# Value products of the first attention in 256-column matmuls, with a newly planned order

**Profiler page.** How to read it: one execution, slowest core, us unless ns; L and a number is a source line. 1 busy time by engine, 2 the same in 40 slices (tenths; PEclk the granted TensorE clock), 3 DMA queues, 4 the chain that set the end, 5 groups by cost and what they waited for, 6 DMA issues and landing times.

```text
span 1214.9 us, 40994 instructions
## 1 busy us (share of the span) xinstructions
PE 1170.2 (96%) x15424; PEld 904.0 (74%) x15424; DVE 1033.3 (85%) x3938; ACT 995.4 (82%) x3096; POOL 969.5 (80%) x957
## 2 busy tenths in 40 slices
PE   8999999999999999999999999999999999999885
PEld 7777777787777777887777877778777878786653
DVE  6798798889988899789889898888898888978883
ACT  6797988888877989897888888879889798976772
POOL 2778797779875898698968698876897789888983
PEclk9999999999999999999999999999999999999998
DMA  6001010001010101010100101010010010001010
GB/s 218 18 12 25 11 39 13 17 19 23 21 27 16 29 22 22 18 24 21 23 24 15 28 18 30 16 26 12 21 22 9 20 30 18 21 19 30 14 30 17
DMA packets 31061, 31.49 MB, mean 26 GB/s; under 512 B 12561, under 2 KB 21393, under 8 KB 30737
## 3 DMA queue, kind: packets, MB, share of 16 engines
q1 hardware_dynamic: 30432, 28.08, 9.3%
q10 hardware_dynamic: 432, 0.79, 0.2%
HBM read 9.98 MB, written 2.10 MB: 10 GB/s over the span
## 4 chain that ended last, share of the span: by engine, by line
PE 56%; POOL 24%; DVE 11%; issue 7%; ACT 2%; DMA 0%; POOLq 0%; DVEq 0%; ACTq 0%
PE psum L589 8%; PE psum L616 8%; POOL r L1134 5%; PE psum L602 5%; PE psum L740 4%; POOL rnorm L1151 4%; PE psum L625 3%; PE psum L564 3%; PE psum L689 3%; PE psum L724 3%; PE psum L717 3%; POOL r L1157 3%; POOL b_prob L1164 3%; POOL prob L1114 3%; POOL rnorm L1147 2%
## 5 line engine op out<-in xcount | busy, mean ns | idle before, releaser
L784 ACT ACTIVATE prob<-prob,negmax 128x512 f32<-128x512 f32 (+3 forms) x512 | 285.6, 561 | 14.3 <-DVE negmax L922 12.5
L922 DVE CUSTOM_DVE_ANT_0 prob<-psum,causal 128x512 f32<-128x512 f32 (+3 forms) x512 | 231.1, 483 | 5.6 <-PE psum L589 4.8
L1114 POOL TENSOR_SCALAR prob<-prob,rowinv 128x384 f32<-128x384 f32 (+1 forms) x256 | 161.1, 642 | 63.1 <-DVE rowinv L928 62.8
L839 ACT ACTIVATE b_prob<-b_prob,b_negmax 128x128 f32<-128x128 f32 x512 | 200.3, 397 | 2.3 <-DVE b_negmax L995 2.1
L1134 POOL TENSOR_TENSOR r<-r 128x512 f32<-128x512 f32 x128 | 162.6, 1274 | 24.5 <-DVE r L961 24.1
L589 PE MATMUL psum<-k_t,q_t 64*128 64x384 f32 (+3 forms) x1024 | 177.1, 451 | 1.2 <-DVE prob_t L934 0.7
L616 PE MATMUL psum<-prob_t,v 128*64 128x128 f32 x2560 | 164.7, 276 | 0.9 <-issue 0.6
L616 PEld LDWEIGHTS psum<-prob_t,v 128*64 128x64 f32 x2560 | 137.6, 137 | 29.5 <-issue 16.9
L995 DVE CUSTOM_DVE_ANT_0 b_prob<-psum,band,rnorm 128x128 f32<-128x128 f32 x512 | 147.6, 347 | 8.1 <-PE psum L689 7.0
L1164 POOL TENSOR_TENSOR b_prob<-b_prob,b_rowinv 128x1024 f32<-128x1024 f32 x64 | 121.6, 1899 | 29.5 <-DVE b_rowinv L1015 29.4
L1117 POOL TENSOR_TENSOR prob<-prob,rowinv 128x512 f32<-128x512 f32 x96 | 97.9, 1044 | 47.6 <-DVE rowinv L928 47.5
(11 more groups left out here) (101 smaller groups left out, 2836.8 us busy)
## 6 DMA issues: line engine op xcount, KB each, us to landing
vb_mid<-vb SPq DMA_DIRECT2D x112, 128.0 KB, 2.3
x_t<-in_x_t SPq DMA_DIRECT2D x8, 256.0 KB, 2.8
x_n<-in_x SPq DMA_DIRECT2D x8, 256.0 KB, 3.0
out<-x SPq DMA_DIRECT2D x16, 128.0 KB, 1.8
x<-x SPq DMA_DIRECT2D x64, 31.8 KB
wqkv<-in_wqkv SPq DMA_DIRECT2D x1, 1536.0 KB, 11.3
x<-x SPq DMA_DIRECT2D x48, 0.2 KB
w<-in_w SPq DMA_DIRECT2D x1, 682.0 KB, 13.0
```

The lines of the kernel that those rows point to most:

```text
L784: last = af(pr, pr, ACT.Exp, bias=negmax[:, k % 4, o:o + 1], scale=-1.0, accum_out=rowsum[:, k % 4, o:o + 1])
L839: last = af(pr, pr, ACT.Exp, bias=b_negmax[:, a, o:o + 1], scale=-1.0, accum_out=b_rowsum[:, a, o:o + 1])
L922: vec.tensor_tensor_reduce(prob[:, k % PROBS, h, p * K:(p + 1) * K], bank[:, p * K:(p + 1) * K], causal[:, S - K:S], -E ** -0.5, 3.0e38, A ...
L1114: last = gp.tensor_scalar(pr, pr, rowinv[:, k % 4, h:h + 1], 1.0, ALU.mult, ALU.mult)
```

**Starting point.**

| | us |
|---|---|
| median of 3 runs | 1214.71 |
| lowest, highest | 1214.54, 1214.90 |
| profiled execution, its own time | 1216.7 |
| span of the profiled execution | 1214.9 |
| TensorE busy | 1170.2 (96%) |
| VectorE busy | 1033.3 (85%) |
| ScalarE busy | 995.4 (82%) |
| GpSimd busy | 969.5 (80%) |

**Reference program.**

```python
q = q.reshape(batch, seq, N_GROUPS, GROUP_SIZE, D_HEAD)
scores = jnp.einsum('bqgre,bkge->bgrqk', q, k) / jnp.sqrt(jnp.float32(D_HEAD))
probs = jax.nn.softmax(jnp.where(causal_mask, -1000000.0, scores), axis=-1)
z = jnp.einsum('bgrqk,bkge->bqgre', probs, v)      # both heads r of a group g use the same v
out = jnp.einsum('bshe,ehd->bsd', z.reshape(batch, seq, N_HEADS, D_HEAD), W_out) + b_out
x = layernorm(x + out)
# then two layers of local attention (8 heads, window 64) and gated feed-forward, and a layernorm
```

**Change tried.** Where a tile has one pair of heads in a unit (i = 2 and 3), the value products of two neighbouring units are done in one step, after the second unit; where it has two or four, the step stays one a unit. In all of them a matmul now takes two pairs at once, 256 columns, for the same `v`. `prob_t` has four buffers in place of two. The planner's durations, switch costs, its weight for the way to the end (`PULL`) and its priorities (`HURRY`) are other numbers, so every engine's order is planned anew. The scratch memory for dynamic DMA is set to 1024.

```diff
-PROBS, PROB_TS, V_RING = 3, 2, 6
+PROBS, PROB_TS, V_RING = 3, 4, 6
+DUO = {(b, i, c): (b, i, c - c % 2) for b, i, c in UNITS}
...
-SWITCH, TABLES, SHY, PULL = 97, 1283, 0, 0.00835
-HURRY = {("act", "a_k"): -100, ("act", "a_q"): 100, ("act", "a_turn"): -100, ("act", "a_value"): 200, ("act", "b_exp"): -400,
...
+SWITCH, TABLES, SHY, PULL = {"128x128": 200, "64x128": 150, "128x64": 119, "64x64": 97}, 1283, 100, 0.01270
+HURRY = {("act", "a_k"): 150, ("act", "a_q"): 750, ("act", "a_turn"): 150, ("act", "a_value"): 550, ("act", "b_exp"): -450,
...
-                prob_t_free = unit(k - PROB_TS) and ("pe", "a_value", unit(k - PROB_TS))
-                step("pe", "a_scores", u, 1.66 * np_ * K + 85,
+                prob_t_free = unit(k - PROB_TS) and ("pe", "a_value", DUO[unit(k - PROB_TS)])
+                step("pe", "a_scores", u, 1.66 * np_ * K + 64,
...
-                step("pe", "a_value", u, np_ * (i + 1) * 231, [("act", "a_turn", u), ("dve", "a_turn", u), ("dve", "a_v", t)], COLS,
-                     [[("act", "a_value", u)]])
-                step("act", "a_value", u, copy_ns("act", P * np_), [("pe", "a_value", u), ("pe", "a_out", two_back)])
+                if DUO[u] != u or np_ > 1:
+                    d = DUO[u]
+                    step("pe", "a_value", d, 430 * max(np_ // 2, 1) * (i + 1),
+                         [("act", "a_turn", u), ("dve", "a_turn", u), ("act", "a_turn", d), ("dve", "a_turn", d), ("dve", "a_v", t)], COLS,
+                         [[("act", "a_value", d)]])
+                    step("act", "a_value", d, copy_ns("act", P * max(np_, 2)), [("pe", "a_value", d), ("pe", "a_out", two_back)])
...
-            step("dve", "b_length_" + s, k, 735, [("act", "b_square_" + s, k), before and ("pool", "b_inverse_" + s, before)])
-            step("pool", "b_inverse_" + s, k, 1470, [("dve", "b_length_" + s, k), before_2 and ("act", "b_exp", (*before_2, 1))])
-            step("pool", "b_rotated_" + s, k, 1010, [("dve", "b_turn_" + s, k)])
+            step("dve", "b_length_" + s, k, 797, [("act", "b_square_" + s, k), before and ("pool", "b_inverse_" + s, before)])
+            step("pool", "b_inverse_" + s, k, 1616, [("dve", "b_length_" + s, k), before_2 and ("act", "b_exp", (*before_2, 1))])
+            step("pool", "b_rotated_" + s, k, 1229, [("dve", "b_turn_" + s, k)])
...
-                        start += SWITCH
+                        start += SWITCH[s.mode.split()[0]]
...
+            def two_pairs(k, np_, i, h, p, j):
+
+                if np_ == 1:
+                    o = (h * (i + 1) + j) * E
+                    return prob_t[:, k:k + 2, :, o:o + E]
+                n = np_ * (i + 1) * E
+                turned_tile = prob_t[:, k, :, h * n:(h + 1) * n].rearrange("p q (c j n) -> p c q j n", c=np_, n=E)
+                return turned_tile[:, p:p + 2, :, j, :]
+
             def value(b, i, c):
...
-                for p in range(np_):
+                for p in range(0, max(np_, 2), 2):
                     for j in range(i + 1):
                         for h in range(2):
                             g = 2 * ((c + p) // 2) + h
-                            o = ((h * np_ + p) * (i + 1) + j) * E
-                            last = mm(bank[half(h), p * P:(p + 1) * P], v[:, (NT * b + j) % V_RING, g * E:(g + 1) * E],
-                                      prob_t[:, k % PROB_TS, :, o:o + E], start=(j == 0), stop=(j == i))
+                            last = mm(bank[half(h), p * P:(p + 2) * P], v[:, (NT * b + j) % V_RING, g * E:(g + 1) * E],
+                                      two_pairs(k % PROB_TS, np_, i, h, p, j), start=(j == 0), stop=(j == i))
...
-                np_ = PAIRS_OF[i]
+                np_ = max(PAIRS_OF[i], 2)
...
-    nc = _bacc.Bacc("TRN2", target_bir_lowering=False, num_devices=1)
+    nc = _bacc.Bacc("TRN2", target_bir_lowering=False, num_devices=1, dynamic_dma_scratch_size=1024)
```

More of the change, by code:

```diff
@@ L78 @@
        "sp": dict.fromkeys(("pe", "act", "dve", "pool", "sp"), 2900)}
-SWITCH, TABLES, SHY, PULL = 97, 1283, 0, 0.00835
-HURRY = {("act", "a_k"): -100, ("act", "a_q"): 100, ("act", "a_turn"): -100, ("act", "a_value"): 200, ("act", "b_exp"): -400,
[L81 to L85, removed]
+SWITCH, TABLES, SHY, PULL = {"128x128": 200, "64x128": 150, "128x64": 119, "64x64": 97}, 1283, 100, 0.01270
+HURRY = {("act", "a_k"): 150, ("act", "a_q"): 750, ("act", "a_turn"): 150, ("act", "a_value"): 550, ("act", "b_exp"): -450,
+         ("act", "b_gelu"): 1500, ("act", "b_h"): 1150, ("act", "b_turn_f"): 1750, ("act", "b_turn_p"): 50,
+         ("act", "b_turn_qk"): 200, ("act", "b_value"): 50, ("dve", "a_q"): -50, ("dve", "a_v"): 50, ("dve", "a_y"): -250,
+         ("dve", "b_gate"): 500, ("dve", "b_h"): 200, ("dve", "b_max"): -200, ("dve", "b_turn_k"): 50, ("dve", "b_turn_qk"): 400,
+         ("dve", "b_w2"): 200, ("dve", "b_wo"): 50, ("dve", "end_stats"): -400, ("dve", "tables"): 350, ("pe", "a_k"): 50,
+         ("pe", "a_scores"): 300, ("pe", "b_scores"): 200, ("pe", "b_turn_p"): 100, ("pe", "b_turn_qk"): 100,
+         ("pe", "b_wo"): -50, ("pool", "a_deviation"): -100, ("pool", "a_norm"): 3350, ("pool", "a_scale"): 100,
+         ("pool", "b_deviation"): 50, ("pool", "b_inverse_k"): 800, ("pool", "b_norm"): 2100, ("pool", "end"): 9250,
+         ("pool", "end_deviation"): -850, ("pool", "x_res"): -1350}
 FULL, HALF, COLS, QUARTER = "128x128", "64x128", "128x64", "64x64"
@@ L123, in make_plan @@
             step("act", "a_k", t, copy_ns("act", 512), [("pe", "a_k", t)])
-            step("pe", "a_v", t, 858, [("sp", "x_t", (b,)), ("pe", "a_value", ((n - V_RING) // NT, NT - 1, CA - 1))], FULL, [[("dve", "a_v", t)]])
+            step("pe", "a_v", t, 858, [("sp", "x_t", (b,)), ("pe", "a_value", ((n - V_RING) // NT, NT - 1, CA - 2))], FULL, [[("dve", "a_v", t)]])
             step("dve", "a_v", t, copy_ns("dve", 512), [("pe", "a_v", t)])
@@ L142, in make_plan @@
                 step("dve", "a_turn", u, copy_ns("dve", np_ * K), [("pe", "a_turn", u)])
-                step("pe", "a_value", u, np_ * (i + 1) * 231, [("act", "a_turn", u), ("dve", "a_turn", u), ("dve", "a_v", t)], COLS,
-                     [[("act", "a_value", u)]])
-                step("act", "a_value", u, copy_ns("act", P * np_), [("pe", "a_value", u), ("pe", "a_out", two_back)])
-            step("pe", "a_out", t, 1785, [("act", "a_value", (b, i, end))], FULL, [[("dve", "a_y", t)]])
+                if DUO[u] != u or np_ > 1:
[4 more added lines that the diff above has]
+                    step("act", "a_value", d, copy_ns("act", P * max(np_, 2)), [("pe", "a_value", d), ("pe", "a_out", two_back)])
+            step("pe", "a_out", t, 1785, [("act", "a_value", DUO[b, i, end])], FULL, [[("dve", "a_y", t)]])
             step("dve", "a_y", t, 941, [("pe", "a_out", t), ("pool", "x_res", (b,)), ("pool", "a_norm", two_back)])
@@ L180, in make_plan @@
         for s in range(2):
-            step("dve", "b_max", (*k, s), 840, [("pe", "b_scores", k), ("pool", "b_inverse_q", k), before_2 and ("pe", "b_turn_p", before_2)])
-            step("act", "b_exp", (*k, s), 1540, [("dve", "b_max", (*k, s))], "exp")
+            step("dve", "b_max", (*k, s), 1075, [("pe", "b_scores", k), ("pool", "b_inverse_q", k), before_2 and ("pe", "b_turn_p", before_2)])
+            step("act", "b_exp", (*k, s), 1555, [("dve", "b_max", (*k, s))], "exp")
         step("dve", "b_inverse", k, 110, [("act", "b_exp", (*k, 1))])
@@ L195, in make_plan @@
             g = (l, n // GROUP)
-            step("dve", "b_stats", g, 520 * GROUP, [("sp", "b_shift", ahead), ("sp", "b_shift", k), ("pe", "b_turn_f", group_2)])
+            step("dve", "b_stats", g, 539 * GROUP, [("sp", "b_shift", ahead), ("sp", "b_shift", k), ("pe", "b_turn_f", group_2)])
             step("pool", "b_deviation", g, 800, [("dve", "b_stats", g)])
@@ L424, in last_unit, with last_value @@
             return (b, i, CA - PAIRS_OF[i])
+        def last_value(b, i):
+            return DUO[last_unit(b, i)]
         def tile(n):
@@ L603, in turn @@
                 last.then_inc(turned, 1)
+            def two_pairs(k, np_, i, h, p, j):
[5 more added lines that the diff above has]
+                return turned_tile[:, p:p + 2, :, j, :]
             def value(b, i, c):
                 np_, k = PAIRS_OF[i], UNIT[b, i, c]
-                pe.wait_ge(prob_t_act, nth("act", "a_turn", (b, i, c)))
-                pe.wait_ge(prob_t_dve, nth("dve", "a_turn", (b, i, c)))
+                newest = (b, i, c + max(np_, 2) - np_)
+                pe.wait_ge(prob_t_act, nth("act", "a_turn", newest))
+                pe.wait_ge(prob_t_dve, nth("dve", "a_turn", newest))
                 pe.wait_ge(v_ready, nth("dve", "a_v", (b, i)))
                 bank, = claim("a_value", b, i, c)
-                for p in range(np_):
+                for p in range(0, max(np_, 2), 2):
                     for j in range(i + 1):
@@ L621, in out_a @@
                 pe.wait_ge(wout_in, 16)
```

(2 more changed lines are left out.)

**After the run.** The edit saved 1.1% of the run time.

The kernel after takes 1201.05 us (median of 4 runs, 1199.04 to 1201.58) against 1214.62 us for the kernel before beside it: a ratio of 0.9886 with a 95% interval of 0.9869 to 0.9903, about 14 us less. The profiled execution has a span of 1199.3 us against 1214.9 us.

A forecast was written before the change was run, and what follows sets the result against it. TensorE was taken to bound the kernel until 1088 us. From 1214.7 us, 11 us for the value products and 4 us for the new plan were taken off, giving about 1199.5 us, range 1184 to 1212 us.

The forecast's parts named there:

- 11 us for the value products: First attention's value products: TensorE time falls from about 167 us to 156 us with 320 wider pairs and 112 steps.
- TensorE sets the pace until the last stretch: Up to 1088 us TensorE is 98% to 99% busy without slack; in the last 127 us other engines decide.
- A step costs about 0.16 us beyond its matmuls: Value products: each TensorE step costs about 0.16 us on top of about 0.217 us per pair of matmuls.
- What goes is the start of 64 steps, which are switches of the array's shape: Value products: steps fall from 176 to 112, while multiply time hardly changes; most of the 11 us.
- Another 4 us: Whole plan: dearer switches and fewer shape changes for scores and transposes too save 4 us more.
- The last stretch keeps its work and its length: Last 127 us, TensorE busy for 100 us: unchanged by the new kernel.
- The way to the other side: Last two tiles' value products wait for two units; second attention fed worse or last stretch longer: about 1225 us; slower 0.09.

**Why the prediction was right in size and partly wrong in its reasons.**

The prediction was 1199.5 us, by 11 us for the value products and 4 us for the new plan; 1201.05 us was measured. That the sum came out so close is in part luck: the part up to the end of the first attention became 22.5 us shorter, not 15, and the part behind it 7 us longer, not 0.

**TensorE sets the pace until the last stretch: right.** It is busy for 99% of the time up to the end of the first attention, before and after. When matmuls that changed the array's shape were added in an unchanged order, the time rose by the whole of their cost.

**A step costs about 0.16 us beyond its matmuls, since it changes the shape of the array: right in size.** 128 changes added in an unchanged order cost 19.5 us, 0.152 us each. The Trainium skill, page "TensorEngine Tiling (Array Packing)", section "Key Properties", says that changing the tiling mode drains TensorE. That a change costs time fits it; that a drain is what costs it, no run here shows.

**"What goes is the start of 64 steps, which are switches of the array's shape": here the reasoning failed.** It counted one change of shape for each step that the merging removes, in whatever order. The plan decides that. Merged steps planned with the old numbers have 445 changes against 440 before, and took 1241.9 us, 27 us more than before, although the value products fell by the same 10 us as in the kernel after. The new planner numbers with unmerged steps have 427 changes and took 1223.9 us. It takes merged steps and the new prices together to bring the changes down, to 355 in the kernel after; with the new prices as the only new numbers they are 356, but that kernel took 1234.0 us, in an order that leaves TensorE idle for 61.9 us in all against 44.7 us before.

**The main cause of the measured gain is those 85 fewer changes of shape, in an order that keeps TensorE fed.** At 0.152 us they are about 13 us, an estimate, since that price was measured for one pair of shapes. The 256 columns themselves add about 3 us at most: with two matmuls of 128 columns in the same order the kernel took 1204.3 us. Taking the price of a change out of the new plan alone brought 137 changes more and 1232.0 us, though only 13 us of that loss lay in the part up to the end of the first attention, where 125 of the changes were; the other 18 us were a longer last part, of which 17 us were at half the clock.

The balance of the part up to the end of the first attention, which is 22.5 us shorter: 13 us for 85 changes (389 to 304), 3 us for the width, 4 us less idle time, and 5.7 us of work moved behind it. This adds to 26 us, 3 us too much, so no term is surer than that. With the new prices as the only new numbers, and as many changes (356), TensorE was busy for 9 us more in this part than in the kernel after; so part of the gain may be shorter waits that the busy time hides, and the share of the changes is not shown to the microsecond. The four buffers of `prob_t`, which every kernel with merged steps had, and the scratch memory for dynamic DMA were not tried apart.

**"Another 4 us" for the new plan: mis-sized, and not a term that can be added.** The plan's numbers are a loss of 9 us alone and are worth 41 us on top of the merged steps (1241.9 to 1201.05 us). Of this the prices alone brought 8 us, all in the last part: up to the end of the first attention they cut TensorE's busy time by 6.7 us, but its idle time rose by 7.9 us. The priorities, the weight of the way to the end and the durations brought the rest, as fewer waits and a shorter last part. Of the 41 us, 27 us are less time at half the clock in the last part (37.9 to 10.8 us).

**"The last stretch keeps its work and its length": wrong by 7 us.** From the last output product of the first attention to the end it takes 129.5 us against 122.7 us, with 5.7 us more of TensorE's work left over. The time at half the clock is the same (10.3 and 10.8 us), so this is not the clock. The 22 us by which the first attention ends sooner are paid back by a third.

**The way to the other side was named, by a mechanism that was in part another.** The prediction named a later output of the first attention, a worse-fed second attention and a longer last stretch, at about 1225 us. The merged steps under the old plan lost 26 us in the last part, but their first attention did not end later: its last matmul starts at 1090.3 us against 1092.2 us before. TensorE spent 37.9 us of that last part at a granted clock of 0.50, against 10.3 us before, and the rest of the part is as long as before (109.5 and 110.9 us). Whether waits of TensorE led to the lower clock or followed from it stays open.

**What to carry to other kernels.**

On an engine that is never idle, count what stands at the borders of steps, not only the work inside them: here a change of the array's shape costs as much as one or two short matmuls. A group of instructions whose busy time falls by 10 us has not saved 10 us; the cut at the end of a stage shows what was saved. When steps of a planned kernel are merged, the plan must be priced and tuned again, and the two halves of such a change can each lose while the whole gains. Where two kernels differ in a part in which TensorE often waits, compare the time that each spends at either clock before looking for another cause.

**What the runs showed of the hardware.**

A change of the shape in which TensorE's array is used cost 0.152 us on average over 128 changes between 128x64 and 128x128 (0.143 us by the part up to the end of the first attention alone). A float32 matmul of only 16 columns (two records) cost about 0.11 us, measured over 128 of them. One of 128 columns took as much on average, but in pairs on both halves of the array, while the short ones used one half. In the last part, where TensorE is idle for 22% to 27% of the time, the mean granted clock lay between 0.87 and 0.96, as stretches at 0.50 of 10 to 38 us in all; up to the end of the first attention it was 1.00 in every kernel. At 0.50 the twelve matmul records of a feed-forward step took 5.49 us against 2.59 to 2.80 us at 1.00.
